# List entries two tiles a turn, and the first expert's names, rows and weight split before the block ends

## The diff under test

GpSimd sends the list entries of the last batches two tiles a turn, where a batch ends at tile 23 or later. The gathers of names for the first four groups and of rows for the first three move from the experts' block into the end of the second stage's block, and so does the split of the first expert's `W1`. For that, the row and result buffers become parts of `x_stream`, and the split weights, `who` and their semaphores are allocated ahead of both blocks.

```diff
+HELD, AHEAD = 6, 4
...
+def alloc_turn(nc, ctx, m):
...
+    at = HELD * 2
+    m.rows = [m.x[:, 2 * s:2 * s + 2, :] for s in range(HELD)]
+    m.res = [m.x[:, at + 2 * s:at + 2 * s + 2, :] for s in range(2)]
...
+def name_rows(pool, m, r, n):
+    for i in range(2):
+        pool.indirect_dma_start(
+            out=m.who[n % HELD][:, i, :], out_offset=None, in_=r.lists[:, :],
+            in_offset=bass.IndirectOffsetOnAxis(ap=m.get[:, 2 * n + i:2 * n + i + 1], axis=0))\
+            .then_inc(m.who_in[n % HELD], 16)
...
+def fetch_rows(pool, m, r, n):
+    pool.wait_ge(m.who_in[n % HELD], 32 * (n // HELD + 1))
+    for i in range(2):
+        pool.indirect_dma_start(
+            out=m.rows[n % HELD][:, i, :], out_offset=None, in_=r.rows[:, :],
+            in_offset=bass.IndirectOffsetOnAxis(ap=token_of(m, n, i), axis=0)).then_inc(m.rows_in[n % HELD], 16)
...
@@ ffn_and_training, gpsimd @@
+            def per_turn(last):
+                return 2 if last >= TILES - 9 else 1
+
...
-                    if last + u - first == t:
+                    if last + (u - first) // per_turn(last) == t:
                         send_tile(u)
...
-                if last + t - first >= TILES:
-                    send_tile(t)
+                assert last + (t - first) // per_turn(last) < TILES
+
+            pool.wait_ge(*HP("xb", TILES - 1))
+            for s in range(2):
+                pool.memset(m.res[s], 0.0).then_inc(m.emptied, 1)
+            pool.wait_ge(*CD("get", 0))
+            pool.wait_ge(m.put_done, 16 * TILES * TOPK)
+            name_rows(pool, m, r, 0)
+            pool.wait_ge(m.rows_done, 16 * TILES * BATCH)
+            fetch_rows(pool, m, r, 0)
+            for n in range(1, AHEAD):
+                name_rows(pool, m, r, n)
+                if n > 1:
+                    fetch_rows(pool, m, r, n - 1)
...
@@ ffn_and_training, vector, behind the cast to get @@
+            for i in range(2):
+                dve.wait_ge(*m.W1A(f"upper{i}", 0))
+                dve.tensor_tensor(half_of(m.w1s[1], i), half_of(m.w1, i), half_of(m.w1s[0], i), ALU.subtract)\
+                   .then_inc(m.W1D[f"lower{i}"], 1)
...
@@ ffn_and_training, scalar, at the end @@
+            act.wait_ge(m.w1_in, 32)
+            act.wait_ge(*HP("xb", TILES - 1))
+            for i in range(2):
+                act.activation(half_of(m.w1s[0], i), half_of(m.w1, i), ACT.Copy).then_inc(m.W1A[f"upper{i}"], 1)
...
@@ experts, gpsimd @@
-            for s in range(2):
-                pool.memset(res[s][:, :, :], 0.0).then_inc(emptied, 1)
-            pool.wait_ge(m.put_done, 16 * TILES * TOPK)
-            pool.wait_ge(m.rows_done, 16 * TILES * BATCH)
-
...
-            for n in range(AHEAD):
-                name(n)
-                if n:
-                    fetch(n - 1)
```

More of the change, by code:

```diff
@@ L196, in alloc_mix, with sem, token_of, half_of @@
     m.dmask = sb("dmask", [P, 2, STEPS])
+def alloc_turn(nc, ctx, m):
+    def sem(name):
+        return ctx.enter_context(nc.semaphore(name))
+    at = HELD * 2
+    m.rows = [m.x[:, 2 * s:2 * s + 2, :] for s in range(HELD)]
+    m.res = [m.x[:, at + 2 * s:at + 2 * s + 2, :] for s in range(2)]
+    m.w1s = [ctx.enter_context(nc.sbuf_tensor(f"d_w1_{part}", [P, KH, HIDDEN], FP32R))
+             for part in ("upper", "lower")]
+    m.who = [ctx.enter_context(nc.sbuf_tensor(f"d_who{s}", [P, 2, ENTRY], FP32)) for s in range(HELD)]
+    m.who_in = [sem(f"d_who_in{s}") for s in range(HELD)]
+    m.rows_in = [sem(f"d_rows_in{s}") for s in range(HELD)]
+    m.emptied = sem("d_emptied")
+    m.W1A = Steps(sem("w1_act"), "upper0 upper1")
+    m.W1D = Steps(sem("w1_dve"), "lower0 lower1")
+def name_rows(pool, m, r, n):
[4 more added lines that the diff above has]
+            .then_inc(m.who_in[n % HELD], 16)
+def token_of(m, n, i):
+    return m.who[n % HELD][:, i, TOKEN:TOKEN + 1].bitcast(I32)
+def fetch_rows(pool, m, r, n):
[4 more added lines that the diff above has]
+            in_offset=bass.IndirectOffsetOnAxis(ap=token_of(m, n, i), axis=0)).then_inc(m.rows_in[n % HELD], 16)
+def half_of(ap, i):
+    n = ap.shape[1] // 2
+    return ap[:, i * n:(i + 1) * n, :].rearrange("p k c -> p (k c)")
 def load_w1(sp, nc, m, a, e, s):
@@ L1629, in pair @@
             return [sb(f"{name}_{part}", shape, FP32R) for part in ("upper", "lower")]
-        w1 = pair("d_w1", [P, KH, HIDDEN])
+        w1 = m.w1s
         w2 = pair("d_w2", [P, FT, CH])
-        HELD, AHEAD = 6, 4
-        rows = [sb(f"d_rows{s}", [P, 2, CH]) for s in range(HELD)]
-        who = [sb(f"d_who{s}", [P, 2, ENTRY]) for s in range(HELD)]
+        rows, who, res = m.rows, m.who, m.res
         share = sb("d_share", [ROWS, BATCH, 2])
@@ L1642, in experts @@
         hs = [pair(f"d_hid{s}", [P, FT, GROUP]) for s in range(2)]
-        res = [sb(f"d_res{s}", [P, 2, CH]) for s in range(2)]
         PARTS = ((0, 0), (1, 0), (0, 1))
-        who_in = [sem(f"d_who_in{s}") for s in range(HELD)]
-        rows_in = [sem(f"d_rows_in{s}") for s in range(HELD)]
-        added, emptied = sem("d_added"), sem("d_emptied")
+        added, emptied, rows_in = sem("d_added"), m.emptied, m.rows_in
         passed = {e: sem(f"d_passed_{e}") for e in ("dve", "pe", "act")}
@@ L1651, in experts @@
         TE = Steps(sem("turn_pe"), "turned")
-        W1A = Steps(sem("w1_act"), "upper0 upper1")
-        W1D = Steps(sem("w1_dve"), "lower0 lower1")
+        W1A, W1D = m.W1A, m.W1D
         W2A = Steps(sem("w2_act"), "upper0 upper1")
@@ L1671, in comes @@
             return not isinstance(e, int) or e < EXPERTS
-        def halves(ap, i):
-            n = ap.shape[1] // 2
-            return ap[:, i * n:(i + 1) * n, :].rearrange("p k c -> p (k c)")
         @block.gpsimd
         def _(pool):
-            for s in range(2):
-                pool.memset(res[s][:, :, :], 0.0).then_inc(emptied, 1)
-            pool.wait_ge(m.put_done, 16 * TILES * TOPK)
-            pool.wait_ge(m.rows_done, 16 * TILES * BATCH)
             def name(n):
@@ L1687, in name @@
                     pool.wait_ge(added, 32 * (n - HELD + 1))
[L1688 to L1695, removed]
+                name_rows(pool, m, r, n)
             def fetch(n):
-                pool.wait_ge(who_in[n % HELD], 32 * (n // HELD + 1))
                 if n >= HELD:
                     pool.wait_ge(*TE("turned", n - HELD))
[L1701 to L1704, removed]
-            for n in range(AHEAD):
-                name(n)
-                if n:
-                    fetch(n - 1)
+                fetch_rows(pool, m, r, n)
             for n in range(N):
@@ L1719, in _ @@
                     pool.indirect_dma_start(
-                        out=out[:, :], out_offset=bass.IndirectOffsetOnAxis(ap=token(n, i), axis=0),
+                        out=out[:, :], out_offset=bass.IndirectOffsetOnAxis(ap=token_of(m, n, i), axis=0),
                         in_=res[n % 2][:, i, :], in_offset=None, compute_op=ALU.add).then_inc(added, 16)
@@ L1747, in split_w1 @@
                 yield 6
-                if slot % GROUPS == 0:
+                if slot % GROUPS == 0 and n:
                     e = expert(slot, turn)
@@ L1751, in split_w1 @@
                         dve.wait_ge(*W1A(f"upper{i}", e))
-                        dve.tensor_tensor(halves(w1[1], i), halves(m.w1, i), halves(w1[0], i), ALU.subtract)\
+                        dve.tensor_tensor(half_of(w1[1], i), half_of(m.w1, i), half_of(w1[0], i), ALU.subtract)\
                            .then_inc(W1D[f"lower{i}"], 1)
@@ L1760, in split_w2 @@
                         dve.wait_ge(*W2A(f"upper{i}", e))
-                        dve.tensor_tensor(halves(w2[1], i), halves(m.w2, i), halves(w2[0], i), ALU.subtract)\
+                        dve.tensor_tensor(half_of(w2[1], i), half_of(m.w2, i), half_of(w2[0], i), ALU.subtract)\
                            .then_inc(W2D[f"lower{i}"], 1)
@@ L1821, in split_w1 @@
                     for i in range(2):
-                        act.activation(halves(w1[0], i), halves(m.w1, i), ACT.Copy).then_inc(W1A[f"upper{i}"], 1)
+                        act.activation(half_of(w1[0], i), half_of(m.w1, i), ACT.Copy).then_inc(W1A[f"upper{i}"], 1)
             def split_w2(n, slot, turn):
@@ L1831, in split_w2 @@
                     for i in range(2):
-                        act.activation(halves(w2[0], i), halves(m.w2, i), ACT.Copy).then_inc(W2A[f"upper{i}"], 1)
+                        act.activation(half_of(w2[0], i), half_of(m.w2, i), ACT.Copy).then_inc(W2A[f"upper{i}"], 1)
             def gelu(n, slot, turn):
@@ L1914, in program @@
         r.rows = nc.dram_tensor("normed", (TOKENS + SPARE, CH), FP32, kind="Internal").ap()
+        alloc_turn(nc, ctx, m)
         with ExitStack() as for_ffn:
```

## What the kernel has to compute

```python
def _L1_ffn_ref(x, Wg, bg, W1, b1, W2, b2):
    logits = xt @ Wg + bg
    probs = jax.nn.softmax(logits, axis=-1)
    gate_vals, exp_idx = jax.lax.top_k(probs, K)
    ...
    keep = pos < capacity
    ...
    buf = buf.at[eidx, pos_c].add(jnp.where(keep[:, None], xk, 0.0))
    h = jax.nn.gelu(jnp.einsum('ecd,edf->ecf', buf, W1) + b1[:, None, :], approximate=True)
    ye = jnp.einsum('ecf,efd->ecd', h, W2) + b2[:, None, :]
    gathered = ye[eidx, pos_c] * (gv * keep.astype(gv.dtype))[:, None]
    out = jnp.sum(gathered.reshape(K, T, Dx), axis=0)
```

## Baseline

| what | before |
|---|---|
| time, median of three runs | 1509.64 us |
| the profiled execution: time, span | 1512.22 us, 1510.4 us |
| busy: PE, DVE, ACT, POOL | 1284.3, 1047.0, 646.2, 752.1 us |
| PE busy and granted clock, 980 to 1000 us | 3.52 of 20 us, 0.50 |
| the same, 1000 to 1015 us | 4.04 of 15 us, 0.50 |
| the same, 1015 to 1030 us | 11.44 of 15 us, 0.81 |
| the same, 1045 to 1100 us | 54.50 of 55 us, 1.00 |
| the same, 1200 to 1490 us | 285.65 of 290 us, 1.00 |

### One profiled run, no edit

How to read it: one execution, slowest core, us unless ns; L and a number is a source line. 1 busy time by engine, 2 the same in 40 slices (tenths; PEclk the granted TensorE clock), 3 DMA queues, 4 the chain that set the end, 5 groups by cost and what they waited for, 6 DMA issues and landing times. The chain is left out here.

```text
span 1510.4 us, 33399 instructions
## 1 busy us (share of the span) xinstructions
PE 1284.3 (85%) x12579; PEld 1155.8 (77%) x12579; DVE 1047.0 (69%) x2978; ACT 646.2 (43%) x1770; POOL 752.1 (50%) x1036
## 2 busy tenths in 40 slices
PE   3589999999999668888878888639999999999996
PEld 1477777877777547777777777428999999999995
DVE  3668888888888557877877877425767667667664
ACT  0024444444444325545545544215544545445451
POOL 0034444444444334546656654564475565665652
PEclk9579999999999769999999999759999999999998
DMA  7120000000000110000101100112334334434332
GB/s 154 30 83 3 2 3 2 3 2 2 2 3 2 40 49 18 22 22 22 22 15 26 26 15 23 25 49 60 79 74 99 74 78 102 75 78 99 50 47 25
DMA packets 77340, 60.59 MB, mean 40 GB/s; under 512 B 37338, under 2 KB 71678, under 8 KB 77182
## 3 DMA queue, kind: packets, MB, share of 16 engines
q1 hardware_dynamic: 57214, 37.33, 9.6%
q0 software_dynamic: 19968, 21.14, 8.8%
HBM read 38.44 MB, written 19.99 MB: 39 GB/s over the span
## 5 line engine op out<-in xcount | busy, mean ns | idle before, releaser
L1850 ACT ACTIVATE d_hid<-bank,expert_b 128x246 f32<-128x246 f32 x320 | 131.7, 463 | 215.7 <-PE bank L1881 211.2
L1719 POOL DMA_INDIRECT out<-d_res,d_who x80 | 130.0, 1625 | 159.1 <-DVE d_res L1807 134.0
L1779 DVE TENSOR_TENSOR d_hid_lower<-d_hid,d_hid_upper 128x492 fp32r<-128x492 f32 x160 | 103.5, 675 | 126.1 <-ACT d_hid_upper L1842 126.1
L1881 PE MATMUL bank<-d_xg_upper,d_w_upper 128*128 128x246 f32 x640 | 180.4, 282 | 8.7 <-DVE d_xg_lower L1770 5.2
L1899 PE MATMUL bank<-d_w_upper,d_hid_upper 128*123 128x256 f32 x640 | 183.0, 286 | 0.0
L1881 PE MATMUL bank<-d_xg_lower,d_w_upper 128*128 128x246 f32 x640 | 180.1, 281 | 0.0
L1899 PE MATMUL bank<-d_w_lower,d_hid_upper 128*123 128x256 f32 x640 | 179.9, 281 | 0.0
L1881 PE MATMUL bank<-d_xg_upper,d_w_lower 128*128 128x246 f32 x640 | 179.7, 281 | 0.0
L1899 PE MATMUL bank<-d_w_upper,d_hid_lower 128*123 128x256 f32 x640 | 179.2, 280 | 0.0
L582 POOL TENSOR_TENSOR a_xf<-a_xf,a_hT 128x256 f32<-128x256 f32 x128 | 86.5, 697 | 122.1 <-DVE a_xf L643 122.1
L599 POOL TENSOR_TENSOR a_kq<-a_kq,a_tot 128x128 f32<-128x128 f32 x192 | 88.9, 475 | 94.8 <-PE bank L841 94.3
(11 more groups left out here) (293 smaller groups left out, 3496.8 us busy)
## 6 DMA issues: line engine op xcount, KB each, us to landing
expert_w<-in_L_ffn_W SPq DMA_DIRECT2D x16, 1024.0 KB, 5.3
x_stream<-in_L_attn_query SPq DMA_DIRECT2D x64, 64.0 KB, 2.3
out<-b_x SPq DMA_DIRECT2D x64, 64.0 KB, 4.6
normed<-y_stream SPq DMA_DIRECT2D x64, 64.0 KB
wmod<-in_L_wmod SPq DMA_DIRECT2D x2, 1536.0 KB, 8.3
d_who<-lists,get POOLq DMA_INDIRECT x80, 2.5
d_rows<-normed,d_who POOLq DMA_INDIRECT x80, 2.8
out<-d_res,d_who POOLq DMA_INDIRECT x80
```

Of the source, the lines that this page charges most:

```text
L1719: pool.indirect_dma_start(out=out[:, :], out_offset=bass.IndirectOffsetOnAxis(ap=token(n, i), axis=0), in_=res[n % 2][:, i, :], in_offset= ...
L1779: dve.tensor_tensor(hs[slot % 2][1][:, fs, :], hid[:, fs, :], hs[slot % 2][0][:, fs, :], ALU.subtract).then_inc(HD[f"lower{j}"], 1)
L1850: act.activation(hid[:, f, :], m.bank[1 + j][:, (f % 2) * GROUP:(f % 2 + 1) * GROUP], ACT.Gelu_apprx_tanh, bias=m.b1[s][:, f:f + 1]).then_ ...
L1881: last = pe.matmul(m.bank[1 + f // 2][:, (f % 2) * GROUP:(f % 2 + 1) * GROUP], w1[w][:, k, f * P:(f + 1) * P], xg[slot % 2][x][:, k * GROU ...
```

## On the chip

Run time stayed within half a per cent, up by 0.34%.

The changed kernel takes 1514.31 us (median of seven runs, 1511.72 to 1516.14) against 1509.64 us before, measured beside it (median of seven, 1506.01 to 1511.75): a ratio of 1.0034 with a 95% interval of 1.0019 to 1.0048. It is slower by about 5 us. The profiled execution took 1516.14 us, with a span of 1514.4 us.

A forecast was written before the change was run, and what follows sets the result against it. The prediction took PE's first transposes, held behind the block's exit, to set the end: -11 us from the earlier start and +13 or so from the exit made about +2 us, hence 1512 us, range 1508.3 to 1516 us.

The forecast's parts named there:

- early start: Boundary before the experts: fewer queued list entries and names sent at 988.7 would bring the rows some 11 us earlier.
- What sets the end at this place: Boundary between second stage and experts: whatever moves PE's first transposes, at 1009.29, moves the end by as much.
- The exit of the block: End of the second stage's block: fourteen indirect DMAs ahead of it delay its opening, a loss of 13 us or so.
- the exit waits for the DMAs: Second stage's exit: opens near 1009.6 if it waits for the last landing, near 1013.6 if it takes 7.0 us again.
- strongest way to a slower end: Second stage's exit: again 7.0 us after the last issue, with a late list landing ahead of the first names: 1515 us.
- The doubled sends: Second stage: doubled list entries add about 2.5 us to GpSimd, idle 2.42 us there: a few tenths in all.
- The early weight split: Boundary before the experts: the split no longer waits there, but was never last, being done long before 1009.
- a short exit without open gathers: End of the first stage: without open gathers the exit is short, as PE stood idle 0.74 us there.

## Review

### Why the prediction was right

The forecast was 1512 us, between 1508.3 and 1516 us, with a chance of 0.52 for a change within 0.2% and of 0.41 for a slower kernel. The measured 1514.31 us lies in the range, slower by 0.34%, so the second of the two came. The path was the one forecast: the gathers ahead of the exit hold PE's start back by more than the early start gains. Two things in it were not right: the exit was taken to wait for GpSimd's DMAs, and its size was put too low.

*What sets the end at this place.* The forecast said that whatever moves PE's first transposes of the experts moves the end by as much. They moved from 1009.29 to 1015.05, 5.8 us later, and the last addition into the output is issued 4.9 us later. That step held, roughly.

*The early start, put at 11 us.* The last gather of the first group's rows was issued at 994.88 and landed near 997.6 (at 2.7 us a landing), against 1009.25 before: 11.7 us earlier. This step held.

*The exit of the block, put at a loss of 13 us or so.* This is the main cause of the outcome. The end of a block is a meeting of all engines; GpSimd now reaches it only after fourteen indirect DMAs, at 1008.33 instead of 989.82, and it takes 6.7 us more before any engine goes on. The first rows lie ready from 997.6 to 1015.0, so the exit costs 17.4 us where the early start had won 11.7: 5.7 us lost. With the gathers alone moved back behind the exit, and everything else of the change kept, the kernel took 1502.8 us, a ratio of 0.9944 (0.9925 to 0.9963) to the kernel before, where the whole change has 1.0034 (1.0019 to 1.0048). So the rest of the change makes the kernel faster, and the place of the gathers turns that into a loss.

*The term that was mis-sized, and its reason.* That loss was put at 13 us and measured 17.4. The forecast had the last gather begin at 1006.6 and left two sizes for the exit open, 2.7 us for the landing of that gather or 7.0 us again from its issue, and took the middle, about 1011.6. (On landing its own terms give 1009.3, not the 1009.6 that it states.) The gather began at 1007.38, and the exit opened 7.6 us after that. The forecast's reason, that the exit waits for the DMAs, did not hold; the landing has no part in it: with GpSimd kept busy for 3.80 us between its last gather and the exit, the exit opened 10.47 us after that gather's end and again 6.68 us after GpSimd's last work, long after the rows had landed. Nor does the number of gathers matter much: with four ahead of the exit instead of fourteen it took 5.86 us, and the kernel 1501.92 us. The forecast's strongest way to a slower end, 1515 us, had nearly the right price for the exit; the late landing of a list entry that it added was not seen.

*The doubled sends, put at a few tenths of loss in the second stage.* The second stage shows no clear loss. From the first boundary to the end of the last `put` it was 461.55 us before, 459.67 us in the changed kernel and 462.03 us with the sends alone changed (`put` holds the places of a tile's list entries). But the sends are a gain at the stage's end, which the forecast named as removed work and did not price by itself. It spoke of ten entries queued behind the last `put`; ten stand in a row there, but only five begin after it (983.77 to 988.86), and in the changed kernel two. With the sends alone changed GpSimd's last send ends 2.5 us after the last `put` (984.68 less 982.18) instead of 6.1 us (989.82 less 983.70). The sends alone, in the kernel before, gave 1503.79 us, a ratio of 0.9944 (0.9924 to 0.9963).

*The early weight split, put at nothing.* The forecast said that the split was never last, and PE is indeed released by the rows in every kernel that gathers them behind the exit. Its place is not without effect, though. With the gathers back behind the exit and the split and the clearing of the result buffers left ahead of it, the transposes start 10.2 us after the exit (991.00 to 1001.18), against 13.3 us in the kernel before and 13.2 us with the sends alone changed. Most of that is the second gather of names, here from the start of its issue to its landing; the issue alone took 1.92 us before, while VectorE split the weights, and 0.96 us with the gathers back, where the split was over (the chain of work; first the kernel before, then the one with the gathers back):

```profile
998.45 6.57 DMA d_who<-lists,get
```

```profile
993.06 3.85 DMA d_who<-lists,get
```

Ahead of the exit 1.1 us are lost again, so that from the last `put` to the transposes it is 19.35 us, against 21.28 us with the sends alone. The times, 1502.8 and 1503.79 us, cannot be told apart. Whether the split, the clearing or the load of the next weights, which starts earlier too, makes the names land sooner was not tried. In the changed kernel none of it counts, since its first rows are in long before the exit opens.

*What stays open.* What the exit does in those 5.5 to 6.7 us after GpSimd arrives was not found, nor whether it is the indirect DMAs ahead of it that make it long. The forecast took the end of the first stage, where PE stood idle for only 0.74 us, for a short exit without open gathers. The trace of the kernel before does not bear that out:

```profile
521.51 0.38 ACT L759 ACTIVATE y_stream<-bank 128x256 f32<-128x256 f32 x1 [3.24 <-PE bank L902]
522.15 0.41 SPq L201 DMA_DIRECT2D expert_w<-in_L_ffn_W  x1
522.17 0.20 POOL L1085 MEMSET c_ones<- 128x128 f32 x1 [7.20 <-POOLq L486]
```

That exit opened 0.3 us after ScalarE's last work, but GpSimd had been idle for 7.20 us by then, so a price of 5.5 to 6.7 us after its arrival would have been hidden there. Of the gain of the sends alone, 5.6 us at least by its interval, 4.3 us lie between the last `put` and the transposes; the rest is not explained.

### What to carry to other kernels

Before moving work ahead of a meeting of all engines, add up when the engine that does the work will reach the meeting: work that another engine waits for is not early if it is followed, on the same side, by ten more pieces that nobody needs yet. Price the meeting itself from the trace, from each engine's last work to the first instruction behind it, and mind which engine came last: here it was 0.3 us after ScalarE at one meeting and about 6 us after GpSimd at the next, and the short one did not show GpSimd's price. If there is a queue on the last engine to arrive, thinning that queue is the change to try first, alone.

### What the runs showed of the hardware

A price was found that no one had asked for. In the changed kernel GpSimd clears the result buffers while VectorE works out the slots. VectorE's instructions of that moment took 1.2 to 1.5 us instead of 0.2 to 0.4, and all ended when the memsets did, at 985.7 (timeline; first the changed kernel, then the one with the sends alone, where GpSimd clears nothing then):

```profile
984.24 1.49 DVE L1426 TENSOR_SCALAR c_upto<-c_upto 128x8 f32<-128x8 f32 x1
984.32 1.43 DVE L1427 TENSOR_SCALAR c_short<-c_count 128x32 f32<-128x32 f32 x1
984.41 1.34 DVE L1431 TENSOR_TENSOR c_past<-c_place,c_count 128x80 f32<-128x80 f32 x1
...
984.69 1.01 POOL L1211 MEMSET x_stream<- 128x512 f32 x2
```

```profile
984.21 0.17 DVE L1367 TENSOR_SCALAR c_upto<-c_upto 128x8 f32<-128x8 f32 x1
984.29 0.36 DVE L1368 TENSOR_SCALAR c_short<-c_count 128x32 f32<-128x32 f32 x1
984.38 0.28 DVE L1372 TENSOR_TENSOR c_past<-c_place,c_count 128x80 f32<-128x80 f32 x1
```

From the end of the last `put` to the end of the cast to `get` it is 6.02 or 6.03 us in all four kernels that clear the buffers there, and 4.99 us in the two that do not: 1.0 us on the way to the first gather. The four also have the early weight split, but its ScalarE part had ended by then (at 982.94 in the changed kernel) and its VectorE part starts later (988.13). The Trainium skill, in "GPSIMD Engine Reference", section "Specifications", has the two engines share their SBUF interfaces, with contention for VectorE instructions in a 2-port perf mode or with two SBUF inputs; that VectorE's instructions stayed until the memsets ended agrees with contention between the two. Which of them was itself held up, and which only queued behind another, the traces do not show; the first begins 0.45 us before the record of the memsets.

The exit was the other surprise: 5.54, 5.86, 6.17, 6.68 and 6.68 us from GpSimd's last work to the first instruction behind it, in the five kernels where GpSimd was clearly last. What follows ScalarE's or VectorE's last work was much shorter: 0.26 us at the end of the first stage, and 0.27 us where the gathers stand behind the exit. The Trainium skill, in "DMA: Bandwidth & Descriptors", section "Anatomy of one DMA — SWDGE (gpsimd) path", puts a DMA's fixed part at about 2.0 us; the median landings of 2.4 to 2.8 us of the gathers here are somewhat above it, and the exit is longer than such a landing by more than 2.5 us in every run.
